# First load of the first ring slot issued from the queue of ScalarE instead of that of SyncE

## The chip, the cores and the metric

One core of one Trainium2 chip. The metric is the device time of one execution in microseconds (us), median over several runs, lower is better.

## What is computed

The reference is a weighted mean over 12500 buckets for 512 rows of weights, all in float32:

```python
out = jnp.matmul(inputs, embeddings)          # (512, 12500) x (12500, 64)
s = jnp.sum(inputs, axis=-1, keepdims=True)   # (512, 1)
out = jnp.where(s > 0, out / s, jnp.zeros_like(out))
```

The host packs both inputs into one array `packed` of 12500 rows, one per bucket: 64 embedding values, then the 512 weights of that bucket (`WIDTH` = 576 floats, 2304 bytes). Some 28.8 MB have to be read once; the output is small (0.13 MB).

## The kernel before

A chunk is 128 buckets, one on each partition. The chunks come in five kinds, in this order, and all the loads are issued by SyncE (SP) on its own DMA queue (L119 to L138):

- `head`, 1 chunk (L121): 128 rows of 2304 bytes.
- `ring`, 4 slots (`SLOTS`) of 6 chunks (`CHUNKS`), used in 3 rounds (`ROUNDS`), so 12 loads. Each gives a partition one row of 13824 bytes (6 buckets), 1728 KB in all. The first four are issued at once (L123). Those of rounds 1 and 2 (L127) wait for `slot_used[s]` to reach three per round: TensorE, VectorE and GpSimd each count it up when they have read the slot.
- `shrinking`, blocks of 6, 5, 3, 2, 2 and 1 chunks (L131), each with its own place and semaphore, so without a wait ahead of the issue.
- `tail`, 5 single chunks (L135), and `rest`, the last 84 buckets, in two pieces (L137, L138).

Each load counts up a semaphore of its own by 16 when it has landed: `head_loaded`, `slot_loaded[s]`, and so on. The consumers take the chunks in the order above and wait for these semaphores:

- TensorE multiplies the embeddings of each chunk (as weights, 128x64) with its 512 weights columns (128x512) and adds up in PSUM `products` (`multiply`, L147): 2 matmul instructions for a chunk in the profile, 12 for a slot. For tail and rest it instead makes `by_row` (L155), where products and sums come out with the output's rows on the partitions.
- VectorE adds the weights of 4 of a slot's 6 chunks, two at a time, into `lane_acc` (L200); GpSimd adds the other two into `pool_acc` (L269). These sums over the chunks give the denominator.
- ScalarE only copies `products` out of PSUM at the end (L262), after `products_done`, and issues one of the two stores of the result (L264). Its table for the copy is loaded by an instruction that the compiler puts ahead of the copies, which runs at the start of the kernel.

At the end TensorE turns the copied products and the summed lanes into `by_row`, VectorE compares, inverts and multiplies (L232 to L245), and the result is stored from SP (L140) and from ScalarE (L264).

Of the kernel before, what the change touches and what calls it, by code (L numbers as in the profile page):

```python
# [20 lines left out]
CHUNKS = 6  # L21
SLOTS = 4
# [4 lines left out]
HEAD = P  # L27
# [23 lines left out]
def weighted_mean_kernel(nc, packed, out):  # L51

    def rows_of(first, chunks):

        return packed[bass.ds(first, chunks * P), :].rearrange("(p c) f -> p c f", c=chunks)

    with ExitStack() as ctx:
        def sb(name, shape, dt=F32):
            return ctx.enter_context(nc.sbuf_tensor(name, shape, dt))
# [4 lines left out]
        def sem(name):  # L64
            return ctx.enter_context(nc.semaphore(name))

        head = sb("head", [P, WIDTH])
        ring = sb("ring", [P, SLOTS, CHUNKS, WIDTH])
# [18 lines left out]
        slot_loaded = [sem(f"slot_loaded{s}") for s in range(SLOTS)]  # L87
# [28 lines left out]
        def own(half):  # L116
            return slice(TILE_GROUPS * half, TILE_GROUPS * (half + 1))

        @block.sync  # L119
        def _(sp):  # L120
            sp.dma_start(head[:, :], packed[0:HEAD, :]).then_inc(head_loaded, 16)  # L121
            for s in range(SLOTS):
                sp.dma_start(ring[:, s], rows_of(HEAD + s * CHUNKS * P, CHUNKS)).then_inc(slot_loaded[s], 16)  # L123
            with sp.Fori(1, ROUNDS) as r:  # L124
                for s in range(SLOTS):
                    sp.wait_ge(slot_used[s], r * READERS)
                    sp.dma_start(ring[:, s],  # L127
                                 rows_of((r * SLOTS + s) * (CHUNKS * P) + HEAD, CHUNKS)).then_inc(slot_loaded[s], 16)
            for i, n in enumerate(SHRINKING):
                first = FIRST_SHRUNK[i]  # L130
                sp.dma_start(shrinking[:, first:first + n, :],  # L131
                             rows_of(RING_END + first * P, n)).then_inc(shrinking_loaded[i], 16)
            for c in range(TAIL):
                at = SHRINKING_END + c * P
                sp.dma_start(tail[:, c, 1:], packed[at:at + P, :]).then_inc(tail_loaded[c], 16)  # L135
            cut = DIM + TILE_ROWS
            sp.dma_start(rest[0:REST, 1:1 + cut], packed[TAIL_END:BUCKETS, 0:cut]).then_inc(rest_loaded[0], 16)  # L137
            sp.dma_start(rest[0:REST, 1 + cut:], packed[TAIL_END:BUCKETS, cut:]).then_inc(rest_loaded[1], 16)  # L138
            sp.wait_ge(divided, 1)
            sp.dma_start(out[:, own(0), :], result[:, own(0), :]).then_inc(out_stored, 16)  # L140
            sp.wait_ge(out_stored, 32)
# [114 lines left out]

        @block.scalar
        def _(act):
            act.wait_ge(products_done, 1)
            for half in range(TILES):  # L260
                rows = slice(TILE_ROWS * half, TILE_ROWS * (half + 1))
                nc.scalar.copy(turned_in[:, rows], products[:, rows]).then_inc(products_copied, 1)  # L262
            act.wait_ge(divided, 2)
            act.dma_start(out[:, own(1), :], result[:, own(1), :]).then_inc(out_stored, 16)  # L264
# [47 lines left out]
```

## Time and profile before

| | before |
|---|---|
| median of 3 runs | 77.54 us (77.33 to 77.77) |
| the profiled execution | 77.61 us, span 75.5 us |
| mean granted TensorE clock | 0.995 |
| busy: TensorE / VectorE / GpSimd / ScalarE | 51.4 / 43.6 / 37.1 / 1.9 us |
| read from HBM | 28.80 MB, 383 GB/s over the span |
| share of SP's DMA queue (q1) of the 16 DMA engines' time | 92.1% |
| share of ScalarE's DMA queue (q10) | 0.3%, 144 packets, 0.07 MB |

Times in the profile count from the start of the span, which is some 2 us shorter than the execution. The share of the DMA engines can be over 1 in a short stretch, since packets overlap. PE is TensorE, DVE VectorE, ACT ScalarE, POOL GpSimd; SPq and ACTq are the sequencers of SyncE and ScalarE when they issue DMAs. In a row of the timeline the first number is the start, the second the time until the last of the merged instructions ended, and the bracket holds the idle time ahead of it and what ended it.

### The profile page before, as it was taken

The page shows a single profiled execution, that of the slowest core. Times are in us where ns is not written, and L with a number is a line of the kernel's source. Part 1 is how long each engine was busy: PE and PEld are TensorE (multiplying, and loading weights), DVE is VectorE, ACT ScalarE, POOL GpSimd, SP SyncE. Part 2 cuts the span into 40 slices and gives each one's busy share as a digit, 9 for nine tenths or more (in the row PEclk, how much of TensorE's full clock was granted, in tenths as well). Part 3 has the DMA queues.
Part 4 walks back from the last instruction along what each step waited for, and adds up shares of the span by engine and source line. Part 5 has one row for each costly group of instructions (what it writes and reads, how often), then busy time and mean ns, then how long its engine had stood idle before and what let it go on. Part 6 is the DMA issues. An engine that isn't in the chain of part 4 may idle for free.

```text
span 75.5 us, 917 instructions
## 1 busy us (share of the span) xinstructions
PE 51.4 (68%) x312; PEld 17.1 (23%) x312; DVE 43.6 (58%) x46; ACT 1.9 (3%) x3; POOL 37.1 (49%) x39
## 2 busy tenths in 40 slices
PE   0090699979294866849292948667492969999930
PEld 0010222213030302112120303021121214228920
DVE  4530664829192846648291928466483949999050
ACT  6000000000000000000000000000000000003000
POOL 6100674929293756749291938566482955300000
PEclk9999999999999999999999999999999999999998
DMA  0999999999999999999999999999999999999302
GB/s 9 353 417 418 439 417 432 439 418 432 447 410 432 447 410 432 439 410 439 432 410 447 425 403 461 410 417 447 410 425 418 413 418 405 399 392 389 106 0 70
DMA packets 3941, 28.95 MB, mean 383 GB/s; under 512 B 444, under 2 KB 868, under 8 KB 2148
## 3 DMA queue, kind: packets, MB, share of 16 engines
q1 hardware_dynamic: 3796, 28.87, 92.1%
q10 hardware_dynamic: 144, 0.07, 0.3%
q8 instruction: 1, 0.02, 0.1%
HBM read 28.80 MB, written 0.13 MB: 383 GB/s over the span
## 4 chain that ended last, share of the span: by engine, by line
DMA 73%; PE 15%; SPq 5%; issue 2%; DVE 1%; DVEq 0%
DMA ring<-packed_dram 42%; DMA shrinking<-packed_dram 31%; PE products L147 10%; PE by_row L155 5%; SPq L131 2%; SPq L123 2%; SPq L127 1%; SPq L121 1%; DVE result L245 0%; DVE scale L240 0%; DVE positive L232 0%; DVE inverse L234 0%; SPq L124 0%; DVEq L239 0%; DVEq L231 0%
## 5 line engine op out<-in xcount | busy, mean ns | idle before, releaser
L147 PE MATMUL products<-ring 128*64 128x512 f32 x144 | 35.8, 638 | 15.1 <-DMA ring<-packed_dram 15.1
L200 DVE TENSOR_TENSOR lane_acc<-ring,lane_acc 128x1024 f32<-128x1024 f32 x24 | 29.5, 1229 | 22.4 <-DMA ring<-packed_dram 22.0
L269 POOL TENSOR_TENSOR pool_acc<-ring,pool_acc 128x512 f32<-128x512 f32 x24 | 30.6, 1276 | 23.6 <-DMA ring<-packed_dram 22.7
L147 PEld LDWEIGHTS products<-ring 128*64 128x64 f32 x144 | 9.9, 144 | 41.9 <-DMA ring<-packed_dram 26.2
L147 PE MATMUL products<-shrinking 128*64 128x512 f32 x38 | 9.6, 603 | 2.1 <-DMA shrinking<-packed_dram 2.0
L200 DVE TENSOR_TENSOR lane_acc<-shrinking,lane_acc 128x1024 f32<-128x1024 f32 (+1 forms) x8 | 9.3, 1163 | 2.9 <-DMA shrinking<-packed_dram 2.7
L269 POOL TENSOR_TENSOR pool_acc<-shrinking,pool_acc 128x512 f32<-128x512 f32 x4 | 5.1, 1277 | 3.3 <-DMA shrinking<-packed_dram 3.2
L147 PEld LDWEIGHTS products<-shrinking 128*64 128x64 f32 x38 | 2.9, 136 | 8.9 <-DMA shrinking<-packed_dram 5.9
L147 PE MATMUL products<-head 128*64 128x512 f32 x2 | 1.9, 1070 | 3.7 <-DMA head<-packed_dram 3.7
L155 PE MATMUL by_row<-tail 128*64 128x65 f32 x80 | 3.1, 224 | 0.0
L155 PEld LDWEIGHTS by_row<-tail 128*64 128x64 f32 x80 | 2.8, 138 | 0.5 <-issue 0.5
L262 ACT COPY turned_in<-products 128x256 f32<-128x256 f32 x2 | 0.6, 375 | 66.3 <-PE products L147 66.3
L232 DVE TENSOR_SCALAR positive<-by_row 128x2 uint32<-128x2 f32 x2 | 0.3, 155 | 2.3 <-PE by_row L155 2.3
L262 ACT ACT_TABLE_LOAD x1 | 1.3, 1283 | 0.7 <-PEq L305 0.7
L200 DVE TENSOR_TENSOR lane_acc<-head,lane_acc 128x512 f32<-128x512 f32 x1 | 0.7, 697 | 0.9 <-DMA head<-packed_dram 0.9
L147 PEld LDWEIGHTS products<-head 128*64 128x64 f32 x2 | 0.3, 208 | 3.7 <-issue 3.7
L204 DVE MEMSET products<- 128x512 f32 x1 | 0.5, 485 | 0.9 <-PEq L305 0.9
L205 DVE MEMSET lane_acc<- 128x1024 f32 x1 | 0.9, 912 | 0.2 <-issue 0.2
L155 PE MATMUL by_row<-identity,turned_in 128*64 128x64 f32 x16 | 0.7, 226 | 0.1
L224 DVE TENSOR_TENSOR lane_sum<-pool_acc,lane_acc 128x512 f32<-128x512 f32 x1 | 0.7, 687 | 0.0
L227 DVE TENSOR_TENSOR lane_sum<-lane_sum,lane_acc 128x512 f32<-128x512 f32 x1 | 0.7, 686 | 0.0
L272 POOL MEMSET pool_acc<- 128x512 f32 x1 | 0.5, 525 | 0.3 <-POOLq L305 0.3
(18 smaller groups left out, 5.8 us busy)
## 6 DMA issues: line engine op xcount, KB each, us to landing
ring<-packed_dram SPq DMA_DIRECT2D x12, 1728.0 KB, 13.5
shrinking<-packed_dram SPq DMA_DIRECT2D x1, 1728.0 KB, 17.1
shrinking<-packed_dram SPq DMA_DIRECT2D x1, 1440.0 KB, 20.2
tail<-packed_dram SPq DMA_DIRECT2D x5, 288.0 KB, 21.2
shrinking<-packed_dram SPq DMA_DIRECT2D x2, 576.0 KB, 23.3
shrinking<-packed_dram SPq DMA_DIRECT2D x1, 864.0 KB, 21.8
head<-packed_dram SPq DMA_DIRECT2D x1, 288.0 KB, 2.8
shrinking<-packed_dram SPq DMA_DIRECT2D x1, 288.0 KB, 24.0
```

Of the source, the lines that this page charges most:

```text
L121: sp.dma_start(head[:, :], packed[0:HEAD, :]).then_inc(head_loaded, 16)
L123: sp.dma_start(ring[:, s], rows_of(HEAD + s * CHUNKS * P, CHUNKS)).then_inc(slot_loaded[s], 16)
L127: sp.dma_start(ring[:, s], rows_of((r * SLOTS + s) * (CHUNKS * P) + HEAD, CHUNKS)).then_inc(slot_loaded[s], 16)
L131: sp.dma_start(shrinking[:, first:first + n, :], rows_of(RING_END + first * P, n)).then_inc(shrinking_loaded[i], 16)
L147: return nc.tensor.matmul(products[DIM * tile:DIM * (tile + 1), :], chunk[:, 0:DIM], chunk[:, DIM:], start=False, stop=False, skip_group_c ...
L155: mm = nc.tensor.matmul(groups[DIM * t:DIM * (t + 1), half, h, first:first + streamed.shape[1]], held[:, rows:rows + DIM], streamed, start ...
L200: nc.vector.tensor_tensor(lane_acc[:, 0:lanes, :], chunks, lane_acc[:, 0:lanes, :], ALU.add).then_inc(vector_added, 1)
L205: nc.vector.memset(lane_acc[:, :, :], 0.0).then_inc(sums_cleared, 1)
L224: nc.vector.tensor_tensor(lane_sum[:, :], pool_acc[:, :], lane_acc[:, 0, :], ALU.add).then_inc(lanes_summed, 1)
L227: nc.vector.tensor_tensor(lane_sum[:, :], lane_sum[:, :], lane_acc[:, 1, :], ALU.add).then_inc(lanes_summed, 1)
L262: nc.scalar.copy(turned_in[:, rows], products[:, rows]).then_inc(products_copied, 1)
L269: nc.gpsimd.tensor_tensor(pool_acc[:, :], chunk, pool_acc[:, :], ALU.add).then_inc(pool_added, 1)
```

## The change

The first load of ring slot 0 leaves SyncE's program, where it was the second DMA, and becomes the first instruction of ScalarE's. Destination, source and semaphore are the same.

```diff
         @block.sync
         def _(sp):
             sp.dma_start(head[:, :], packed[0:HEAD, :]).then_inc(head_loaded, 16)
-            for s in range(SLOTS):
+            for s in range(1, SLOTS):
                 sp.dma_start(ring[:, s], rows_of(HEAD + s * CHUNKS * P, CHUNKS)).then_inc(slot_loaded[s], 16)
...
         @block.scalar
         def _(act):
+            act.dma_start(ring[:, 0], rows_of(HEAD, CHUNKS)).then_inc(slot_loaded[0], 16)
             act.wait_ge(products_done, 1)
```

ScalarE's program from its start, before (-) and in the changed kernel (+); `ring<-packed_dram` is the load of slot 0:

```order
 L257 UNCONDITIONAL_BRANCH
-L262 ACT_TABLE_LOAD
-L262 COPY turned_in<-products 128x256 x2
-L264 DMA out_dram<-result 128x128
+L259 DMA ring<-packed_dram 128x3456
+L263 ACT_TABLE_LOAD
+L263 COPY turned_in<-products 128x256 x2
+L265 DMA out_dram<-result 128x128
 L57 UNCONDITIONAL_BRANCH
```

The load stands ahead of the table load; the rest keeps its order, one line further down.

SyncE's program from its start:

```order
 L119 UNCONDITIONAL_BRANCH
 L121 DMA head<-packed_dram 128x576
-L123 DMA ring<-packed_dram 128x3456 x4
+L123 DMA ring<-packed_dram 128x3456 x3
 L124 UNCONDITIONAL_BRANCH
 L124 ISA
```

Of the four ring loads behind that of head three are left. The other engines' programs are the same.

## Rows read from the trace of the kernel before

**Rows 1.** The page: chain that ended last, share of the span by engine, by line

```profile
DMA 73%; PE 15%; SPq 5%; issue 2%; DVE 1%; DVEq 0%
DMA ring<-packed_dram 42%; DMA shrinking<-packed_dram 31%; PE products L147 10%; PE by_row L155 5%; SPq L131 2%; SPq L123 2%; SPq L127 1%; SPq L121 1%; DVE result L245 0%; DVE scale L240 0%; DVE positive L232 0%; DVE inverse L234 0%; SPq L124 0%; DVEq L239 0%; DVEq L231 0%
```

**Rows 2.** Stretches of the span, columns in the first line

```profile
core 0: us, PE busy (x) PEld busy (x) DVE busy (x) ACT busy (x) POOL busy (x), PEclk, DMA share, GB/s
2.00:3.24 1.24, 0.00 (x0) 0.00 (x0) 0.77 (x2) 0.02 (x1) 0.22 (x1) 1.00 1.20 383
3.24:8.21 4.97, 1.94 (x2) 0.29 (x2) 0.70 (x1) 0.00 (x0) 0.00 (x0) 1.00 0.97 406
8.21:12.37 4.16, 4.11 (x10) 1.23 (x12) 2.46 (x2) 0.00 (x0) 2.54 (x2) 1.00 1.01 432
12.37:16.50 4.13, 3.77 (x16) 0.94 (x12) 2.46 (x2) 0.00 (x0) 2.55 (x2) 1.00 1.01 432
24.80:41.30 16.50, 11.18 (x48) 3.09 (x48) 9.83 (x8) 0.00 (x0) 10.21 (x8) 1.00 1.01 427
```

**Rows 3.** Timeline of VectorE, head and the first five slots

```profile
3.69 0.70 DVE L200 TENSOR_TENSOR lane_acc<-head,lane_acc 128x512 f32<-128x512 f32 x1 [0.92 <-DMA head<-packed_dram]
8.24 2.49 DVE L200 TENSOR_TENSOR lane_acc<-ring,lane_acc 128x1024 f32<-128x1024 f32 x2 [3.85 <-DMA ring<-packed_dram]
12.38 2.49 DVE L200 TENSOR_TENSOR lane_acc<-ring,lane_acc 128x1024 f32<-128x1024 f32 x2 [1.65 <-DMA ring<-packed_dram]
16.52 2.49 DVE L200 TENSOR_TENSOR lane_acc<-ring,lane_acc 128x1024 f32<-128x1024 f32 x2 [1.64 <-DMA ring<-packed_dram]
20.66 2.49 DVE L200 TENSOR_TENSOR lane_acc<-ring,lane_acc 128x1024 f32<-128x1024 f32 x2 [1.65 <-DMA ring<-packed_dram]
24.81 2.49 DVE L200 TENSOR_TENSOR lane_acc<-ring,lane_acc 128x1024 f32<-128x1024 f32 x2 [1.65 <-DMA ring<-packed_dram]
```

**Rows 4.** Timeline of SyncE, its first issues and that of round 1; then line L123

```profile
0.75 0.42 SPq L121 DMA_DIRECT2D head<-packed_dram  x1
1.22 1.84 SPq L123 DMA_DIRECT2D ring<-packed_dram  x4
13.78 26.79 SPq L127 DMA_DIRECT2D ring<-packed_dram  x8
...
L123 SPq DMA_DIRECT2D ring<-packed_dram x4: 412/428/436, 1.2 to 2.6; - x4
```

**Rows 5.** Chain that ended last, its pieces in order of time, near the end

```profile
42.59 23.76 DMA shrinking<-packed_dram
66.35 0.04 issue
66.39 1.88 PE products L147 x6
68.27 0.52 PE by_row L155 x13
```

**Rows 6.** Stretches around the first bytes, columns as in rows 2

```profile
1.50:1.79 0.29, 0.00 (x0) 0.00 (x0) 0.21 (x1) 0.29 (x1) 0.20 (x1) 1.00 0.00 0
1.79:1.85 0.06, 0.00 (x0) 0.00 (x0) 0.06 (x1) 0.06 (x1) 0.04 (x1) 1.00 1.41 154
```

**Rows 7.** Timeline of ScalarE

```profile
0.74 1.28 ACT L262 ACT_TABLE_LOAD   x1 [0.74 <-PEq L305]
68.36 0.65 ACT L262 COPY turned_in<-products 128x256 f32<-128x256 f32 x2 [66.34 <-PE products L147]
```

**Rows 8.** Timeline of TensorE: weight loads in slots 0 and 2, matmuls of the fifth slot

```profile
9.17 0.23 PEld L147 LDWEIGHTS products<-ring 128*64 128x64 f32 x2 [0.61 <-issue]
10.02 0.23 PEld L147 LDWEIGHTS products<-ring 128*64 128x64 f32 x2 [0.62 <-issue]
...
17.02 0.14 PEld L147 LDWEIGHTS products<-ring 128*64 128x64 f32 x2 [0.29 <-issue]
17.45 0.14 PEld L147 LDWEIGHTS products<-ring 128*64 128x64 f32 x2 [0.28 <-issue]
...
24.83 2.80 PE L147 MATMUL products<-ring 128*64 128x512 f32 x12 [1.35 <-DMA ring<-packed_dram]
```

## The prediction

> **What bounds the kernel now.** I read the chain of waits first. Of the span 73% is DMA into ring and shrinking and 15% TensorE, most of that behind the last landings [rows 1]. Then the stretches: from 8.21 to 41.30 us the 16 DMA engines are busy all the time (share 1.00 to 1.01) at 427 to 432 GB/s, while TensorE works 2.8 of each 4.1 us [rows 2]. The timeline of VectorE shows the same from the consumer's side: slots begin at 8.24, 12.38, 16.52, 20.66 and 24.81 us, a step of 4.14 us each, with 1.65 us of waiting for the ring in front of each [rows 3]. So the stream of bytes sets the time, and the queue never runs dry. From a slot's landing to SP's issue of the next load into it pass 5.54 us (8.24 to 13.78), of the 16.5 us that four slots last [rows 3, 4]. At the end everything hangs on the last landings: the chain leaves DMA at 66.39 us and is TensorE, VectorE and the store from there [rows 5]. A stream that ends earlier moves all of that, one for one.
>
> So only the start counts. The first issue (head, L121) begins at 0.75 us and takes 0.42 us on SP's queue; ring's slot 0 is issued from 1.22 us on, the four ring issues end at 3.06 [rows 4]. No byte moves before 1.79 us, 1.04 us after the issue began; from there to 1.85 us it is 154 GB/s, later 383, then 406 until slot 0 has landed, and only then 432 [rows 2, 6]. Were the rate full at once, head's 288 KB would take 0.68 us (294,912 bytes at 432 GB/s) and slot 0 4.14 us: slot 0 would be there at 1.79 + 0.68 + 4.14 = 6.61 us. It is there at 8.24. The ramp thus costs **1.63 us**. It falls into two pieces. Head is seen at 3.69 us where 1.79 + 0.68 = 2.47 would do: 1.22 us. From head to slot 0 pass 3.69 to 8.24 = 4.55 us against the steady 4.14: **0.41 us**, a second ramp, of the big rows behind the small ones [rows 3].
>
> **The change part by part.**
> - *SP loses one issue.* Slots 1 to 3 go out one place earlier, 0.47 us (0.42 and a gap of 0.05). Nobody is waiting on that: slot 1 lands at 12.38, behind 10 us of queued rows [rows 3, 4]. Worth nothing by itself. SP's next instruction waits for slot 0's readers until 13.7 us, so it isn't late either.
> - *ScalarE gets one issue* at 0.74 us, where its table load of 1.28 us now starts [rows 7]. I price it as SP's: 0.43 us [rows 4]. It pushes the table load to about 1.2 to 2.5 us. What hides it is an idle ScalarE up to its first copy at 68.36 us, 66.34 us of idle [rows 7]. Cost 0; without that cover it would be 0.43.
> - *The same bytes, two queues.* Slot 0's rows are there for the engines with head's instead of behind them. The trace of before has no two queues with loads at once, so I bound it. From above, the second ramp goes altogether, and with it the 0.42 us by which rows reach the last engine later than the first, if I take the issue's length for that: 0.41 + 0.42 = 0.83 us gained. From below, two issues at once slow each other by one issue's length, 0.42 us lost. I take the middle row, the second ramp alone, 0.41 us, because it is the nearest: it is what slot 0's rows lose by coming behind rows of 2304 bytes, and the first ramp (issue to first row, and first row to full rate) has to be paid by whatever transfer is first.
> - *Head lands later, slot 0 about as now or later.* Row by row in turn, 128 rows of head alternate with 128 of slot 0, and both land near 8 us. With equal bytes slot 0 shares first with head, then with slot 1, and lands at most 2 x 4.14 us behind the effective start of the stream (8.24 - 4.14 - 0.68 = 3.42), at 11.7 us. Its consumers then start up to 3.5 us later, with slot 1 already there or almost. They catch up: TensorE needs 2.80 us for a slot of 4.14 [rows 8]. Only its first slot goes at half that pace, 0.85 us from one chunk's weights to the next's instead of 0.43, with a granted clock of 1.00 in the column throughout, so the full level of 2.4 GHz by the profile [rows 2, 8]. Slot 0 is then given back by 11.7 + 5.54 = 17.2 us at the latest. The queue holds rows until 20.66 us, and a load issued by 20.66 - 1.04 = 19.6 us is in time. Cost 0, with 2.4 us to spare.
> - *Rounds 1 and 2, the shrinking blocks, tail, end*: nothing changed, everything on SP's queue, moved as a whole by what the start gives.
>
> Sum, against the profiled execution (77.61 us, span 75.5): 0 + 0 - 0.41 + 0 + 0 = 77.20 us. That execution is 0.07 us above the median of the runs shown (77.54), so against the median I forecast 77.13, given as **77.1 us**, 0.5% less. Less than 0.5% (0.39 us) can't be told from no change in measurements of this kernel: between 77.15 and 77.93 us counts as the same.
>
> **The rivals.**
> - *No effect, 77.5 us.* The DMA engines had work all along: the share is 1.20 (from 2.00 to 3.24 us) and 0.97 in the next stretch [rows 2], so rows available sooner fill no hole; the slow rows of the ramp are slow because they are the first of their size, and they stay so whichever queue they come from. For it: no idle time of the DMA engines between head and ring. Against it: 406 GB/s at a share of 0.97 is rows that take longer than later ones, which looks like latency laid bare, and a second queue could cover it. The Trainium skill ("DMA: Bandwidth & Descriptors", on issuing engines that are not separate DMA queues) states this rule against the change: loads from several engines run on the same 16 DMA engines, and a second issuer saves only the time of issuing. The trace of before, with one queue in use, can't test it. By the rule my 0.41 would be 0.
> - *Both ramps, 76.7 us.* Big rows cover head's start as well: 77.54 - 0.83 = 76.71. For it: the larger piece of the ramp, 1.22 us, lies at head. Against it: the 1.04 us from issue to first row lies ahead of it, and a first row's latency must be laid bare once.
> - *Slower: the issues get in each other's way, 78.0 us.* SP's L121 and ScalarE's new issue start within 0.01 us of each other. If the descriptors of both come from one place by turns, the last engine gets its first row 0.42 us later, and if the second ramp stays, the stream ends 0.42 us later: 77.54 + 0.42 = 77.96. It decides once the stretching is over 0.39 us and no ramp is saved. For it: the 0.42 us of an issue of 128 rows is as long for 2304-byte rows as for 13824-byte ones [rows 4], so the issue costs by the row or by itself, and two might queue. Against it: ring issues follow at 0.47 us without any sign that they are the limit.
> - *Slot 0 starves on its queue, 84 us.* If slot 0 came behind slots 1 to 3, it would land at 20.66, be given back at 26.2, and new rows would start at 27.2: a hole of 6.6 us, 77.5 + 6.6 = 84.1. It decides from a landing after 19.6 - 5.54 = 14.1 us. Nothing in the trace speaks for an unfair split. The Trainium skill's page of the same title (section on queues, rings and completion order) has each DMA engine take its queues in turn, packet by packet; with that this rival is out, and no row of before shows it.
>
> **How the numbers follow.** One ramp saved (0.2 to 0.6 us): 0.50, of which 0.35 beyond 0.39 us, since the middle lies just above it and the piece at head is more likely to give than to take. Both ramps 0.10. No effect 0.25. Issues in each other's way 0.12, of which 0.02 below the bound. Starvation 0.03. Faster: 0.35 + 0.10 = 0.45. Same: 0.15 + 0.25 + 0.02 = 0.42. Slower: 0.10 + 0.03 = 0.13. The range goes from the gain of both ramps, 76.7, to 77.8, which holds no effect with its spread (highest run shown 77.77) and about half of the case of issues in each other's way. The likeliest case by itself is 76.9 to 77.3.
>
> **What would show it.** In the profile of the changed kernel: the first issue of ScalarE at about 0.75 us, table load behind it; the second queue of the DMA table with some 1.77 MB more; head seen by VectorE later than 3.69 us, slot 0 between 8 and 11.7, then slot 1, 2 and 3 about 0.4 us earlier than before, at 12.0, 16.1 and 20.25 us, in steps of 4.14 from slot 2 on; SP's first wait for a slot over before 19.6 us; the chain leaving DMA at about 66.0. Slots 2 and 3 at 16.5 and 20.7 would mean no effect; at 16.9, issues in each other's way; a stretch with a DMA share below 0.9 near 21 us, starvation. I am wrong in the step "second ramp" if slot 3's start moves by less than 0.2 us, and in "one for one" if it moves and the end doesn't.

## The result

| | before | changed |
|---|---|---|
| median of 10 runs each | 77.45 us | 78.06 us (77.97 to 78.25) |
| ratio, 95% interval | 1 | 1.0071 (1.0051 to 1.009) |
| span of the profiled execution | 75.5 us | 76.0 us |
| its own time | 77.61 us | 78.12 us |

The change makes the kernel slower by 0.7%, some 0.55 us by the ratio. The forecast was 0.41 us faster, and the range (76.7 to 77.8) ends below the result. The ratios here and below leave out runs over 1.5% longer than the fastest of their kernel: of the pair here none, but 5 of 8 in e3, 6 of 14 in e9, 7 of 12 in e10, 8 of 14 in e15, 4 of 12 in e6 and 2 of 6 in e12, most of them 1 to 3 us longer than the rest.

VectorE's timeline in the changed kernel, from head to the fifth slot, answers to [rows 3]:

```profile
8.92 0.70 DVE L200 TENSOR_TENSOR lane_acc<-head,lane_acc 128x512 f32<-128x512 f32 x1 [6.15 <-DMA head<-packed_dram]
9.85 2.49 DVE L200 TENSOR_TENSOR lane_acc<-ring,lane_acc 128x1024 f32<-128x1024 f32 x2 [0.23 <-DVE lane_acc L200]
12.81 2.49 DVE L200 TENSOR_TENSOR lane_acc<-ring,lane_acc 128x1024 f32<-128x1024 f32 x2 [0.48 <-DMA ring<-packed_dram]
16.96 2.49 DVE L200 TENSOR_TENSOR lane_acc<-ring,lane_acc 128x1024 f32<-128x1024 f32 x2 [1.65 <-DMA ring<-packed_dram]
21.09 2.49 DVE L200 TENSOR_TENSOR lane_acc<-ring,lane_acc 128x1024 f32<-128x1024 f32 x2 [1.64 <-DMA ring<-packed_dram]
25.24 2.49 DVE L200 TENSOR_TENSOR lane_acc<-ring,lane_acc 128x1024 f32<-128x1024 f32 x2 [1.65 <-DMA ring<-packed_dram]
```

VectorE gets head only at 8.92 us, 5.2 us later. Slot 0 has landed by then too: VectorE takes it without a wait of its own for DMA. Slot 1 comes at 12.81 in place of 12.38 us, and from there on the steps are 4.14 us again, each start 0.43 us later than before (slot 3: 21.09 against 20.66). So the loss is complete before slot 1 has landed, and is only carried along afterwards. The chain of waits, in order of time, shows it at the end, beside [rows 5]:

```profile
43.04 23.80 DMA shrinking<-packed_dram
66.83 0.04 issue
66.88 1.88 PE products L147 x6
68.76 0.52 PE by_row L155 x13
```

The chain leaves DMA 0.49 us later (66.88 against 66.39), and the span is 0.5 us longer. One for one, then.

Head's issue and slot 0's start on time and last about as long as forecast. From the timelines of ScalarE and SyncE:

```profile
0.75 0.39 ACTq L259 DMA_DIRECT2D ring<-packed_dram  x1
1.17 1.28 ACT L263 ACT_TABLE_LOAD   x1 [1.17 <-PEq L306]
...
0.75 0.42 SPq L121 DMA_DIRECT2D head<-packed_dram  x1
1.23 1.87 SPq L123 DMA_DIRECT2D ring<-packed_dram  x3
15.19 25.84 SPq L127 DMA_DIRECT2D ring<-packed_dram  x8
```

SyncE's three ring issues take as long as the four did before (1.87 against 1.84 us): the third of them, slot 3's, takes 0.94 us where none took over 0.44. With slot 0 first on a single queue (e1 and e16 below) the issue begun at the same moment, 2.15 us, takes 0.84 and 0.81 us, so a second queue isn't needed for it. Nobody waits for it: slot 3's rows are due only after slot 2's.

SyncE gets to its first reload at 15.19 us. What has changed is how fast the first bytes come. Two stretches, first before, then in the changed kernel, columns as in rows 2:

```profile
1.50:2.50 1.00, 0.00 (x0) 0.00 (x0) 0.92 (x2) 0.52 (x1) 0.48 (x2) 1.00 0.58 122
2.50:3.50 1.00, 0.00 (x0) 0.00 (x0) 0.27 (x1) 0.00 (x0) 0.00 (x0) 1.00 1.21 422
```

```profile
1.50:2.50 1.00, 0.00 (x0) 0.00 (x0) 0.92 (x2) 0.95 (x1) 0.48 (x2) 1.00 1.00 194
2.50:3.50 1.00, 0.00 (x0) 0.00 (x0) 0.27 (x1) 0.00 (x0) 0.00 (x0) 1.00 0.77 270
```

A packet's bytes and time are booked in full where it starts, so the rate of one short stretch misleads when packets are long; take both together. Before, 544 KB (122 + 422 GB/s for 1 us each) have started by 3.50 us, now 464. The 80 KB less are worth some 0.19 us at 432 GB/s, an estimate. In the trace's packet records, where a row is one packet, the first 16 rows to start were 2304-byte rows before, of which the longest took 0.63 us; now fifteen of the first 16 are rows of 13824 bytes, the median of the 16 is 1.04 us and the longest took 1.90 us, where such a row takes 0.52 us later on. The next listing holds, for slot 3, when the first, the middle, the second-last and the last of the 16 completion writes of the load were made (ns), for kernels of which the experiments tell below. One DMA engine makes one of them; the semaphore counts it 0.40 to 0.52 us later, so that VectorE, at 20.66 us before, starts some 0.45 us behind the 16th.

```
kernel                 length of first 16 rows   slot 3 completed on the engines
                       median     longest        first   middle  15th    16th
before                 132        629            19415   19627   20043   20192
e7, before again       416        658            19481   19662   19938   20075
changed                1041       1896           19592   19815   19972   20615
e8, changed again      1064       1844           19573   19854   20005   20655
e5, late table load    1074       1905           19515   19807   20066   20779
e1, one queue          1229       1808           19673   19899   20255   20703
e16, one queue again   1117       1648           19589   19860   20107   20528
e13, halves first      624        1191           19498   19835   20116   20245
e14, head, halves      310        562            19422   19822   19931   20101
```

The middle engine loses some 0.2 us, and with long rows first (changed, e8, e5, e1, e16) one engine lies another 0.4 to 0.7 us behind all others, where the last lies 0.14 to 0.15 us behind in before and e7. A slot has landed when the last engine is through, so the straggler sets the time.

### The profile page after: what moved, and what is told of

Read it like the earlier page. It is cut to its first block, busy times and chain, and to the rows that moved or that the text cites. A ratio compares the mean times of both kernels' runs of the same rounds, so it can differ in the third digit from the quotient of the medians.

```text
span 76.0 us, 917 instructions
## 1 busy us (share of the span) xinstructions
PE 49.9 (66%) x312; PEld 19.4 (26%) x312; DVE 43.7 (57%) x46; ACT 1.9 (3%) x3; POOL 37.1 (49%) x39
## 3 DMA queue, kind: packets, MB, share of 16 engines
q10 hardware_dynamic: 288, 1.84, 6.6%
## 4 chain that ended last, share of the span: by engine, by line
DMA 74%; PE 15%; SPq 5%; issue 1%; DVE 1%; DVEq 0%
DMA ring<-packed_dram 43%; DMA shrinking<-packed_dram 31%; PE products L147 10%; PE by_row L155 5%; SPq L131 2%; SPq L123 1%; SPq L127 1%; SPq L121 1%; DVE result L245 0%; DVE scale L240 0%; DVE positive L232 0%; DVE inverse L234 0%; SPq L124 0%; DVEq L239 0%; DVEq L231 0%
## 5 line engine op out<-in xcount | busy, mean ns | idle before, releaser
L147 PEld LDWEIGHTS products<-ring 128*64 128x64 f32 x144 | 12.2, 144 | 34.8 <-DMA ring<-packed_dram 20.0
```

What stands on the lines that cost most here:

```text
L147: return nc.tensor.matmul(products[DIM * tile:DIM * (tile + 1), :], chunk[:, 0:DIM], chunk[:, DIM:], start=False, stop=False, skip_group_c ...
```

## The experiments

Four groups of four; within one, all kernels ran on one chip with the kernel before. Ratios are to that.

**e1 and e2: the order, or the second queue?** e1 is the same order of rows on one queue:

```diff
         def _(sp):
+            sp.dma_start(ring[:, 0], rows_of(HEAD, CHUNKS)).then_inc(slot_loaded[0], 16)
             sp.dma_start(head[:, :], packed[0:HEAD, :]).then_inc(head_loaded, 16)
-            for s in range(SLOTS):
+            for s in range(1, SLOTS):
```

> One queue only: SyncE issues slot 0, then head, then slots 1 to 3. Theory 'big rows first' (the start costs more when the first row that each DMA engine handles is one of 13824 bytes, whatever queue it is from): as slow as the changed kernel, about 78.0 us, 0.5 to 0.6 us above the kernel before; first big rows take 0.7 to 1.9 us each. Theory 'two queues' (the loss comes from loads on two queues at once: issues that hinder each other, or rows taken by turns): as the kernel before, 77.5 us.

Measured: 1.0049 (1.0029 to 1.0068), 78.16 us. The loss is there without ScalarE's queue. (It is 0.2% less than with two queues, as in e16 below; the intervals overlap, so a small share of the second queue is neither shown nor ruled out.) Slot 0's rows start at 1.79 us and take up to 1.81 us.

e2 is the changed kernel with `act.wait_ge(products_cleared, 1)` (counted up by VectorE's first memset, so that ScalarE issues at 1.45 us) ahead of ScalarE's load, so that head goes first and two queues still work side by side.

> The changed kernel, but ScalarE issues slot 0 only after VectorE's first memset, at about 1.45 us in place of 0.75, so its rows are there from about 2.5 us on, when head's rows have begun, and still no later than slot 0's rows started before (2.77 us). Two queues work side by side. 'Big rows first': back to the time of the kernel before, 77.5 us (within 0.2). 'Two queues': as slow as the changed kernel, 78.0 us.

Measured: 1.0246 (1.0209 to 1.0282), 79.96 us, worse than either theory said. The profile parts this in two. At the start less is lost than with long rows first: slot 3's last completion is at 20.37 us, against 20.70 in e1 on the same chip. But slot 0 lands late. Its first row moves only at 4.49 us, 3.0 us after its issue, behind 44 rows of slot 1 from SyncE's queue, and VectorE gets it at 14.01 us:

```profile
14.01 5.13 DVE L200 TENSOR_TENSOR lane_acc<-ring,lane_acc 128x1024 f32<-128x1024 f32 x4 [9.56 <-DMA ring<-packed_dram]
19.29 5.13 DVE L200 TENSOR_TENSOR lane_acc<-ring,lane_acc 128x1024 f32<-128x1024 f32 x4 [0.15 <-DVE lane_acc L200]
27.25 2.49 DVE L200 TENSOR_TENSOR lane_acc<-ring,lane_acc 128x1024 f32<-128x1024 f32 x2 [2.83 <-DMA ring<-packed_dram]
```

SyncE's first reload is issued at 18.59 us, the second at 21.16. The stretches show DMA engines without work between slot 3 and the reload (by the packet records only 8 to 15 rows are in progress, mostly 10 or 11, from 19.7 to 21.3 us, where it is 16 just ahead of that):

```profile
18.00:19.00 1.00, 1.00 (x6) 0.28 (x4) 1.00 (x1) 0.00 (x0) 0.92 (x2) 1.00 1.00 429
20.00:21.00 1.00, 1.00 (x8) 0.35 (x6) 0.97 (x2) 0.00 (x0) 0.95 (x1) 1.00 0.55 166
21.00:22.00 1.00, 1.00 (x6) 0.28 (x4) 0.85 (x2) 0.00 (x0) 0.97 (x1) 1.00 0.84 318
```

By its completion writes the fifth slot is there at 26.91 us, 6.54 us after slot 3 (20.37) in place of 4.14, so 2.4 us late. Rows of 13824 bytes that start here take up to 1.38 us, as the first long rows at the kernel's start did.

**e4: the queues exchanged.** ScalarE issues head, SyncE all four ring loads from 0.75 us on.

> The queues exchanged: ScalarE issues head, SyncE the four ring loads from 0.75 us on. 'Big rows first': 78.0 us, as in the changed kernel, since big rows are again there at once. 'Two queues': also about 78.0 us. If only ScalarE's queue is slow for large loads: 77.5 us.

Measured: 1.0053 (1.0032 to 1.0075), 78.19 us. So ScalarE's queue isn't the slow one. Head's short rows even start first here, at 1.78 us, but the long ones follow from 2.29 us on (before: 2.77), the longest takes 1.39 us, and slot 3 completes at 20.69 us. The first 16 rows are all short here, so what matters isn't only the very first row: long rows that follow half a microsecond later cost as much. Before, they followed a full microsecond later, behind most of head.

**e3: short rows first on both queues.** ScalarE loads chunk 0 of slot 0 by itself (rows of 2304 bytes), then the other five. Here and wherever slot 0 comes in two loads below, TensorE and VectorE have a wait for `chunk_loaded` more.

```diff
-            act.dma_start(ring[:, 0], rows_of(HEAD, CHUNKS)).then_inc(slot_loaded[0], 16)
+            first = rows_of(HEAD, CHUNKS)
+            act.dma_start(ring[:, 0, 0:1], first[:, 0:1, :]).then_inc(chunk_loaded, 16)
+            act.dma_start(ring[:, 0, 1:], first[:, 1:, :]).then_inc(slot_loaded[0], 16)
```

> Both queues from 0.75 us on as in the changed kernel, but ScalarE loads slot 0 in two DMAs: its chunk 0 in rows of 2304 bytes first, then chunks 1 to 5 in rows of 11520 bytes. 'Big rows first': the loss is gone, 77.3 to 77.6 us. 'Two queues': it stays, 78.0 us or more (one more issue).

Measured: 1.0076 (1.0037 to 1.0114), a miss for "big rows first". The ratio rests on three runs, and the profiled run, 79.92 us, isn't among them. It has slot 0 only at 12.68 us and SyncE's first reload at 18.19, and then 277 GB/s from 20 to 21 us: a late slot as in e2. Slot 3's last completion lies at 20.49 us, between e2 and e1. How much of the loss in the ratio is the start can't be told from it.

**e5 to e8: is it the table load?** In e5 (changed) and e6 (before) ScalarE's table load waits for slot 1, by a copy of one column of head that nobody reads. e7 and e8 are the two kernels themselves.

> The changed kernel with ScalarE's table load moved from 1.2 us to after slot 1 has landed (some 12.5 us; a copy of one column of head, to a tile that nobody reads, comes behind it). Theory 'table load': its fetch takes one DMA engine away from the first rows, and that engine then ends last in every slot; so slots 2 and 3 come 0.4 to 0.6 us earlier than in the changed kernel and the total is 77.4 to 77.6. 'Big rows first': nothing changes, 78.0 to 78.2 us.

> The kernel before with the same late table load. 'Table load': 0.2 to 0.4 us faster than before, since two DMA engines lie 0.15 to 0.4 us behind the others there. 'Big rows first': no change, 77.5 to 77.8 us.

> The kernel before itself, profiled on this chip as the baseline of this group. Same time as before by construction; in its trace slot 3 is expected 0.3 to 0.5 us earlier than in the changed kernel on the same chip.

> The changed kernel itself, on this chip. Every theory: 0.4 to 0.6 us above the kernel before. 'Big rows first': all or nearly all DMA engines show a first row of 0.7 us or more, and one of them again lies 0.6 us behind the rest.

Measured: e5 1.0072 (1.0041 to 1.0103), e6 0.9999 (0.9979 to 1.0019), e7 1.0002 (0.998 to 1.0025), e8 1.0063 (1.0043 to 1.0082). With the table load at 13.02 us the straggler of e5 is still there, 0.71 us behind the second-last. That theory is out. e7 and e8 repeat the pair on one chip. Slot 3 in e7:

```profile
20.52 2.49 DVE L200 TENSOR_TENSOR lane_acc<-ring,lane_acc 128x1024 f32<-128x1024 f32 x2 [1.65 <-DMA ring<-packed_dram]
```

and in e8:

```profile
21.15 1.23 DVE L200 TENSOR_TENSOR lane_acc<-ring,lane_acc 128x1024 f32<-128x1024 f32 x1 [1.65 <-DMA ring<-packed_dram]
```

**e9 to e12: length or scatter?** Slot 0's rows are long, but they also begin 13824 bytes apart, where head's lie in one piece of 0.29 MB. e9 puts chunk 0 of slot 0 first (short and scattered), e10 the same pieces with head first; both on SyncE's queue.

```diff
         def _(sp):
+            sp.dma_start(ring[:, 0, 0:1], rows_of(HEAD, CHUNKS)[:, 0:1, :]).then_inc(chunk_loaded, 16)
             sp.dma_start(head[:, :], packed[0:HEAD, :]).then_inc(head_loaded, 16)
-            for s in range(SLOTS):
+            sp.dma_start(ring[:, 0, 1:], rows_of(HEAD, CHUNKS)[:, 1:, :]).then_inc(slot_loaded[0], 16)
+            for s in range(1, SLOTS):
```

> One queue, SyncE's: chunk 0 of slot 0 first, as 128 rows of 2304 bytes that lie 13824 bytes apart (spread over 1.77 MB), then head (128 rows of 2304 bytes, one after the other, 0.29 MB), then chunks 1 to 5 of slot 0, then slots 1 to 3. Theory 'size' (the start is dear when the first rows are long): as the kernel before, 77.5 to 77.7 us, slot 3 at about 20.6 us. Theory 'spread' (the start is dear when the first rows lie scattered over much memory, whatever their length): 78.0 to 78.2 us, slot 3 at about 21.1 us, many rows of chunk 0 take 0.4 to 1.4 us in place of 0.09.

> The same pieces on the same queue, but head before chunk 0 of slot 0. Both theories: close to the kernel before. 'Size': 77.4 to 77.7 us, the longer stretch of short rows can only help. 'Spread': 77.5 to 77.8 us, chunk 0's rows are slow as slot 0's are before. Under either, the difference to the run with chunk 0 first is the price of the order alone: 'size' 0, 'spread' 0.4 us.

> The kernel before, and beside head ScalarE reads the first 128 bytes of each of slot 0's 128 rows into a tile that nobody uses. 'Spread': the scattered first reads now come at the very start, beside head, so head lands later (over 4.2 us in place of 3.7 to 3.9); the total is 0.1 to 0.3 us slower, or, if slot 0's rows win it back, the same. 'Size': 128 packets more of 128 bytes cost some 0.1 us at most, head is seen at 3.7 to 4.0 us, total 77.5 to 77.7.

> The changed kernel, but ScalarE loads slot 0 in two DMAs of 3 chunks each, in rows of 6912 bytes (still 13824 bytes apart). 'Size': half the loss, 77.7 to 77.9 us. 'Spread': all of it, 78.0 to 78.3 us.

Measured: e9 1.0025 (0.9991 to 1.0059) and e10 1.0021 (0.9983 to 1.0059), so no price of the order with short rows in the 8 of 14 and 5 of 12 runs behind these ratios. e9's profile shows a run of 79.1 us (slot 3 at 21.80 us), which is why it was repeated as e15. e11, the kernel before with 128 bytes of each of slot 0's rows read beside head, 0.999 (0.9966 to 1.0014): scattered reads of 128 bytes cost nothing here. e12 (changed, slot 0 in two loads of 6912-byte rows): 1.0123 (1.0061 to 1.0185), more than either theory gave. Its start is nearly free, with slot 3 at 20.63 us against e7's 20.52 on another chip. But slot 0 came at 12.33 us and the fifth slot is 0.36 us late (25.13 against 20.63 + 4.14). Its load was issued at 17.08 us and 15 to 17 rows are in progress all the while, so hardly an engine was short of work; two rows that start at 19.73 and 19.79 us take 1.27 and 1.41 us, for which I have no cause:

```profile
20.63 2.49 DVE L202 TENSOR_TENSOR lane_acc<-ring,lane_acc 128x1024 f32<-128x1024 f32 x2 [0.53 <-DMA ring<-packed_dram]
25.13 2.49 DVE L202 TENSOR_TENSOR lane_acc<-ring,lane_acc 128x1024 f32<-128x1024 f32 x2 [2.01 <-DMA ring<-packed_dram]
```

**e13 to e16: the length.** One queue, one chip; ahead of head come scattered rows of slot 0 of 2304 (e15, as e9), 6912 (e13) or 13824 bytes (e16, as e1); e14 has head first, then the halves.

> The same kernel as e9 (chunk 0 of slot 0 in rows of 2304 bytes, 13824 apart, then head), for a profile that can be compared. 'Size': as the kernel before within 0.15 us, slot 3 at 20.5 to 20.8 us. 'Spread': 0.4 to 0.5 us above, slot 3 at 21.1.

> One queue: 3 chunks of slot 0 first (rows of 6912 bytes, 13824 apart), then head, then slot 0's other 3 chunks, slots 1 to 3. Slot 0 lands by 8.5 us, so no slot comes late. 'Size': 0.1 to 0.25 us above the kernel before (slot 3 at 20.65 to 20.85 us against 20.5 to 20.7). 'Spread': 0.4 to 0.5 us above.

> The same kernel as e1 (all of slot 0 first, rows of 13824 bytes, then head), on the chip of this group. Both theories: 0.4 us above the kernel before, slot 3 at 21.1 us, one DMA engine with a first row of about 1.8 us.

> The same pieces with head first. Both theories: as the kernel before, within 0.15 us; it prices the two additional small things of e13 (one more issue, one more wait).

| | first rows | ratio to before | median span (before 75.5) |
|---|---|---|---|
| e15 | 2304 bytes, scattered | 1.002 (0.998 to 1.0059) | 75.2 us, 6 of 14 runs |
| e14 | 2304 bytes, head | 1.0052 (1.0025 to 1.008) | 75.5 us |
| e13 | 6912 bytes, scattered | 1.0057 (1.0033 to 1.0081) | 75.65 us |
| e16 | 13824 bytes, scattered | 1.0044 (1.0024 to 1.0064) | 75.9 us |

The ratios alone mislead: every kernel with slot 0 in two loads (e3, e9, e10, e12 to e15) has 0.3 us more outside its span (2.34 to 2.41 us against 2.0 to 2.15 in all others), for which I have no cause either; e11, which has a semaphore and a load more too, doesn't. In total time e13 and e14 do not differ, and both missed what was expected of them in total (0.1 to 0.25 us and at most 0.15 us above before; measured 0.44 and 0.40 by the ratios; for e13 that would fit "spread"). Inside the span e16 stands apart. VectorE's slot 3 in e14, e13 and e16, in that order:

```profile
20.58 2.49 DVE L204 TENSOR_TENSOR lane_acc<-ring,lane_acc 128x1024 f32<-128x1024 f32 x2 [1.66 <-DMA ring<-packed_dram]
```

```profile
20.73 2.49 DVE L204 TENSOR_TENSOR lane_acc<-ring,lane_acc 128x1024 f32<-128x1024 f32 x2 [1.65 <-DMA ring<-packed_dram]
```

```profile
21.02 2.49 DVE L201 TENSOR_TENSOR lane_acc<-ring,lane_acc 128x1024 f32<-128x1024 f32 x2 [1.65 <-DMA ring<-packed_dram]
```

Against e14 that is +0.44 us for rows of 13824 bytes. The +0.15 for 6912 is no more than lies between two profiles of the kernel before (20.66 and 20.52 us), so it is no price yet. But with slot 0's rows ahead of head's in both, e13 is 0.29 us ahead of e16, and ends with a median span 0.25 us shorter, so most of e16's loss comes with the longer rows and not with the order. The stretches in e14, then e16, show where it goes wrong (530 KB started by 3.50 us against 456):

```profile
1.50:2.50 1.00, 0.00 (x0) 0.00 (x0) 0.92 (x2) 0.52 (x1) 0.48 (x2) 1.00 0.58 124
2.50:3.50 1.00, 0.00 (x0) 0.00 (x0) 0.27 (x1) 0.00 (x0) 0.00 (x0) 1.00 1.24 406
```

```profile
1.50:2.50 1.00, 0.00 (x0) 0.00 (x0) 0.92 (x2) 0.52 (x1) 0.48 (x2) 1.00 1.09 221
2.50:3.50 1.00, 0.00 (x0) 0.00 (x0) 0.27 (x1) 0.00 (x0) 0.00 (x0) 1.00 0.70 235
```

"Size" forecast slot 3 of e13 at 20.65 to 20.85 us, and it came; "spread" would have had 0.4 us or more there too. For e15 "size" forecast no loss in total, and the 6 runs behind its ratio have none (their spans are even 0.3 us shorter than before). Slot 3 at 20.5 to 20.8 us it did not show: the profiled run, 79.72 us, has slot 0 at 10.26 and slot 3 at 22.68 us:

```profile
10.26 2.49 DVE L204 TENSOR_TENSOR lane_acc<-ring,lane_acc 128x1024 f32<-128x1024 f32 x2 [5.11 <-DMA ring<-packed_dram]
22.68 2.49 DVE L204 TENSOR_TENSOR lane_acc<-ring,lane_acc 128x1024 f32<-128x1024 f32 x2 [1.66 <-DMA ring<-packed_dram]
```

This is the same kind of loss, only larger and with short rows first: by the semaphore's counts the 16th engine completes slot 0 at 10.23 us, 1.49 us behind the 15th, and the offset stays. In e9's profiled run it is 0.70 us (9.35 against 8.66). So long rows first are one way to an engine that lags, and not the only one. Nor was the length of a row tried apart from the size of the load: a first load of longer rows was always a larger load too.

## Why the prediction was wrong

- *What bounds the kernel, the ramp of 1.63 us, one for one*: right. The whole difference is made before slot 1 lands and carried to the end (0.43 us at slot 3, 0.49 at the chain's last landing). Of the 1.63 us, though, some 0.45 are no ramp: they pass between an engine's completion write and VectorE's start, at any rate of the stream.
- *SP loses an issue, ScalarE gets one*: right in cost. 0.39 us for the new issue, the table load at 1.17 us, nobody waits for either. SyncE's ring issues did not end earlier, since the third took 0.94 us, and nobody waited for that either.
- *The same bytes, two queues*: this step failed, and in it the sentence that the first ramp has to be paid by whatever transfer is first. That is so, but not at the same price. It costs about 0.4 us more when the DMA engines start on rows of 13824 bytes (e1, e16, e8), or have them beside head's after half a microsecond (e4), than when head's rows of 2304 go ahead. Head, small and alone in front, was a cheap start. My term was a gain of 0.41 us and measured a loss of 0.43. What became of the second ramp can't be read apart, since slot 0 lands with head; the ramp as a whole grew from 1.63 to 2.06 us, by slot 1 (12.81 against 12.38 us).
- *Head lands later, the consumers catch up*: right, by the row-by-row case. Head's and slot 0's rows alternate (58 and 68 of 128 have started by 5.00 us) and both are complete at 8.28 us by the completion writes. The trace thus agrees with the Trainium skill ("DMA: Bandwidth & Descriptors", on queues, rings and completion order) that an engine takes its queues in turn. The page has it drain a packet of typically 9 to 17 descriptors before it switches; here the turn was a single row. The margin in this step was too wide, which the changed kernel, with its reload at 15.19 us, didn't feel. I had a load in time if issued by 19.6 us, that is for a slot 0 that lands by 14.1. In e2 (slot 0 at 14.01, reload at 18.59 us) and e3 (12.68 and 18.19) engines were short of work all the same. My 20.66 us was VectorE's start on slot 3; the first DMA engine was through with it at 19.42 us before.
- *The rival "issues get in each other's way", 78.0 us*: the right time for the wrong reason. Its mechanism needs two issues at once; e1 has one queue and the loss all the same, and neither of the two issues that run side by side got longer.
- *The rival "no effect"*, by the rule that a second issuer saves only the time of issuing: the rule holds as far as it goes, since the queue itself did nothing that stands clear of the intervals (e1 1.0049, e8 1.0063). What changed the time is that a second queue also changes the order of the rows.

**Left open.** Why long rows are served so slowly in the first microseconds, and why one engine falls 0.4 to 0.7 us behind: the runs show that long rows near the front do it, not the queue, the table load or the scatter, but no run looks below a row or parts a row's length from the load's size. Whether e3's loss is of the start or of the late slot. Why about half the runs of the kernels with chunk 0 loaded by itself are 1 to 3 us longer than the rest, and a third of e6's; in e9's and e15's profiles it is one engine that lags from slot 0 on.

## What to carry to other kernels

Where a stream of loads sets the time, its first rows are a choice of their own: a small load of short rows ahead of everything, with nothing long beside it, was worth 0.4 us here, and moving a large load up beside it gave that away. Before moving a DMA to another queue, ask not only what issue time it saves (here none that mattered) but in which order the engines now meet the rows, and when the first consumer gets its complete slot. And read where the last of the DMA engines stands, not the mean rate: the slot waits for it.

## What the runs showed that I had not expected

- In the changed kernel the two queues alternate from the start, row by row. Issued 0.7 us later (e2), the second queue's first row moved 3.0 us after its issue, where a first row at an idle start comes 1.0 us after it; by then 44 long rows of the other queue had begun.
- A late reload is dearer than its gap. In e2 the first reload should have been ready at about 19.6 us (18.59 + 1.04, an estimate), at most 0.2 us after the first engine was through with slot 3 (19.46), and still the next slot came 2.4 us late, with rows of up to 1.38 us. In e3 it should have been ready at 19.23 us, ahead of the first engine's end of slot 3 (19.90), and still VectorE got the next slot at 26.95 us, 5.99 after slot 3 in place of 4.14. So the 1.04 us, read at an idle start, isn't what a reload behind running loads takes; what it waits for is open.
- An offset of one DMA engine, once there, stays. In the changed kernel the last completion of slot 3 is 0.64 us behind the second-last, as it is for slot 0 (8.28 against 7.64 us).
